# A new table of planned times for the dense pass of a four-layer graph network

### Which function is being tuned?

```python
edge_index = jnp.stack([src, dst])
x = _layernorm(x + _L0_gnn_ref(x, edge_index, edge_weight, ...), axis=-1)   # gated weights, graph convolution
x = _layernorm(x + _L1_gnn_ref(x, edge_index, ...), axis=-1)                # max, min, mean, std over edges
x = _layernorm(x + _L2_gnn_ref(x, edge_index, edge_type_8, ...), axis=-1)   # attention, then norm, GELU FFN, norm
x = _layernorm(x + _L3_gnn_ref(x, edge_weight, src, dst, ...), axis=-1)     # max of messages, ReLU MLP
return x
```

### What was edited?

Every entry of the table `AT` gets a new planned time and `PERIOD` goes from 10.9 to 10.3. The steps themselves, their waits and their buffers are the same.

```diff
-    AT = (0, 4, 4.9, 5.6, 8.3, 9.6, 11.1, 12.3, 22, 13.1, 14.3, 15, 15.8, 17, 21.7, 18.5, 19.8, 21.3, 23.1, 25, 36.4, 33.6,
-          34.5, 35.2, 39.9, 40.7, 43.2, 45.1, 47.6, 48.5, 49.7, 52.3, 54.7, 60.6, 63.4, 64.9, 65.7, 76.5, 76.3, 78.8, 81.1,
-          84.3, 86.3, 88.2, 89.4, 91.9, 92.8, 95.2, 96.9, 98.2, 13.2, 9.7, 14.5, 18.1, 18.3)
-    PERIOD = 10.9
+    AT = (0, 5.9, 6.7, 7.4, 10, 10.8, 12.3, 13.5, 20.8, 14.3, 15.5, 17.2, 18, 19.2, 20.5, 20.5, 21.4, 22.3, 23.7, 25.7, 36.3,
+          32.8, 33.9, 35.1, 36.7, 40.2, 42.5, 43.6, 44.7, 46.9, 47.9, 50.3, 52.6, 59, 62.8, 65.6, 69, 75.7, 75.3, 76.2, 78.5,
+          82.6, 83.4, 84.7, 86.1, 87, 88.7, 91.2, 94.6, 95.9, 14.4, 10, 3.3, 9.8, 10.4)
+    PERIOD = 10.3
```

### What does the profiler show before the change?

The page is one execution under the profiler, slowest core; times in us unless marked ns, Lnnn a source line. Parts: engine busy times, 40 slices in busy tenths (PEclk is TensorE's granted clock), DMA queues, the critical chain, the costliest instruction groups (busy, mean ns, idle before and its releaser), DMA issues. The chain is left out here.

```text
span 3546.2 us, 54394 instructions
## 1 busy us (share of the span) xinstructions
PE 3009.0 (85%) x11490; PEld 2015.8 (57%) x11490; DVE 2721.1 (77%) x6900; ACT 2286.8 (64%) x5259; POOL 2503.0 (71%) x2721
## 2 busy tenths in 40 slices
PE   7314999999999977999699999969999997777776
PEld 4202555555555546777599999945555554344343
DVE  4683999999999966877589999959999998233322
ACT  4202999999999976777334333439999998333333
POOL 5776999999999976777344444436666674677776
PEclk9656999999999998999899999989999999888887
DMA  8202445454444433444233333322332221232221
GB/s 280 64 2 63 167 172 175 175 175 170 173 171 173 175 120 102 124 119 124 88 105 107 115 110 113 113 66 77 86 86 86 83 82 55 83 87 83 85 78 53
DMA packets 262118, 404.65 MB, mean 114 GB/s; under 512 B 61938, under 2 KB 104135, under 8 KB 262033
## 3 DMA queue, kind: packets, MB, share of 16 engines
q1 hardware_dynamic: 204920, 304.18, 26.1%
q0 software_dynamic: 44032, 73.90, 8.1%
q10 hardware_dynamic: 13081, 25.69, 2.2%
HBM read 213.15 MB, written 194.37 MB: 115 GB/s over the span
## 5 line engine op out<-in xcount | busy, mean ns | idle before, releaser
L217 POOL TENSOR_TENSOR dn_rstd<-dn_var,w_minus_half 128x4 f32<-128x4 f32 x294 | 303.2, 1035 | 17.9 <-DVE dn_var L202 14.9
L1524 POOL DMA_INDIRECT p_src<-table_x,e_src x196 | 214.6, 1095 | 86.3 <-issue 53.3
L609 POOL DMA_INDIRECT scratch_node_row<-o_own,e_out x196 | 194.7, 993 | 90.5 <-issue 62.5
L1324 PEld LDWEIGHTS d_pair<-w_gru_both,d_xT 128*128 128x128 f32 x784 | 193.6, 328 | 95.6 <-ACT d_xT L1362 93.5
L2358 POOL DMA_INDIRECT out_rows<-m_x,e_out_first x196 | 197.1, 1006 | 62.7 <-issue 58.5
L1324 PE MATMUL d_pair<-w_gru_both,d_xT 128*128 128x256 f32 x784 | 225.7, 432 | 16.9 <-ACT d_xT L1362 14.4
L1524 POOL DMA_INDIRECT m_src<-table_x,e_src_first x196 | 190.5, 972 | 70.2 <-issue 46.9
L1557 POOL DMA_INDIRECT g_src<-scratch_wide,e_src x196 | 191.8, 978 | 61.1 <-issue 44.4
L1524 POOL DMA_INDIRECT a_src<-table_x,e_src x196 | 200.6, 1023 | 47.8 <-issue 37.3
L1837 POOL TENSOR_TENSOR pn_rstd<-pn_var,w_minus_half 128x4 f32<-128x4 f32 x49 | 51.0, 1041 | 256.9 <-DVE pn_var L202 256.9
L1566 POOL DMA_INDIRECT g_own<-in_x,e_dst x196 | 201.7, 1029 | 37.8 <-issue 37.8
(11 more groups left out here) (486 smaller groups left out, 9755.2 us busy)
## 6 DMA issues: line engine op xcount, KB each, us to landing
table_x<-d_x SPq DMA_DIRECT2D x294, 256.0 KB, 2.8
d_x<-in_x_wide SPq DMA_DIRECT2D x97, 262.0 KB
scratch_wide<-d_x SPq DMA_DIRECT2D x97, 262.0 KB, 2.2
out_rows<-d_x SPq DMA_DIRECT2D x97, 256.0 KB
s_x<-in_x ACTq DMA_DIRECT2D x31, 768.0 KB, 5.7
table_x<-g_x SPq DMA_DIRECT2D x49, 256.0 KB, 2.1
scratch_post<-g_post SPq DMA_DIRECT2D x49, 256.0 KB, 2.3
p_rc<-scratch_rcount SPq DMA_DIRECT2D x49, 256.0 KB, 3.6
```

What stands on the lines that cost most here:

```text
L217: pool.tensor_tensor(self.rstd[s][:], self.var[s][:], minus_half[:], ALU.pow).then_inc(self.rooted[s], 1)
L609: pool.indirect_dma_start(out=D["node_row"], out_offset=bass.IndirectOffsetOnAxis(ap=Ed.out[:, t:t + 1], axis=0), in_=self.own[:, t, :], i ...
L1324: mm = pe.matmul(pair[s][:, 2 * t * P:2 * (t + 1) * P], xT[s][:, t:GROUP:TPG], W.gru_both[:], start=True, stop=True, skip_group_check=True)
L1524: pool.indirect_dma_start(out=self.rows[s][:, t * P:(t + 1) * P], out_offset=None, in_=self.table, in_offset=bass.IndirectOffsetOnAxis(ap= ...
```

### How fast was the old version?

| | before |
|---|---|
| time, median of 3 (lowest to highest) | 3550.75 us (3549.93 to 3558.47) |
| time of the profiled execution | 3547.97 us |
| span of the profiled execution | 3546.2 us |
| mean granted TensorE clock | 0.923 |
| window 600 to 700 us (dense pass): busy TensorE matmul / VectorE / ScalarE / GpSimd | 96.88 / 96.37 / 94.78 / 95.68 us |
| same window: granted clock, DMA share | 1.00, 0.49 |
| window 350 to 450 us: the same four | 92.98 / 95.40 / 90.28 / 94.18 us |
| window 1200 to 1300 us: the same four | 92.41 / 88.75 / 89.65 / 89.09 us |

### What happened to the run time?

The kernel needs nearly the same time, 0.46% more.

| | before | after |
|---|---|---|
| median | 3550.21 us (3547.85 to 3559.3, 10 runs) | 3567.08 us (3563.26 to 3576.48, 10 runs) |
| ratio | | 1.0046, 95% interval 1.0034 to 1.0058 |
| span of the profiled execution | 3546.2 us | 3567.1 us |

The changed kernel is slower by about 17 us. The predicted 3555 us was 12 us too low; the range of 3541 to 3572 us held the time, but the case given most weight, within 0.3%, was not the one that came: the time moved by 0.46%.

A forecast was written before the change was run, and what follows sets the result against it. GpSimd was taken to bound the dense pass at 9.95 us per group. Steady state 0, start about +5 us and drain 0 took 3550.75 us to a predicted 3555 us, range 3541 to 3572.

The forecast's parts named there:

- the case given most weight, within 0.3%: Whole kernel: the time stays within 0.3% of the kernel before; chance 0.55, against faster 0.20 and slower 0.25.
- The bound: Dense pass: GpSimd bounds each group of rows at 9.95 us, with nearly no wait for another engine.
- the steady state: Dense pass, per group: GpSimd's ten steps are only permuted, so their sum stays 9.95 us if inputs come in time; 0 us.
- The start: Before the dense pass's first root: a scatter's landing and a load's landing, 2.2 to 2.8 us each, about +5 us, once.
- The drain: End of the dense pass: it crosses as many rounds as before, 0 within 2 us.
- a case in which an input comes late: Dense pass: should one of the 0.2 us margins fail, 98 groups of 0.15 us give 3570 us.
- The faster end: Fill and drain lose waits of over 1 us per group and GpSimd's spans shrink a little: 3538 us; chance of faster 0.20.

### Why was the prediction right in its range and wrong in its cause?

**The main cause.** The kernel got slower, 3550.21 to 3567.08 us, because 42 gathers of GpSimd, the engine that sets the pace, were held by an add on VectorE: 1.55 to 1.56 us in place of 1.04, 21.5 us in all. The prediction had nothing of this.

**The bound was right.** The prediction said that GpSimd sets the pace of the dense pass, 9.95 us per group, with no wait that a new order could take away. After the change no wait of GpSimd for another engine shows from 600 to 1200 us, only 22.6 us ahead of gathers, all issue. The shorter planned period of 10.3 in place of 10.9 brought nothing as such, and ScalarE's shorter wait for roots (26.8 to 8.3 us) did not shorten the group.

**The failed step is the steady state.** The prediction put it at 0 us, on the ground that a queue whose steps are only permuted keeps its sum as long as inputs come in time. The inputs did come in time. The sum did not stay. In the new order the gather of step FIND1 on GpSimd starts within 0.10 us of step BIAS on VectorE, an add with both inputs in SBUF. When BIAS was ahead by 0.03 us or more, the gather was held: 42 x 0.51 = 21.5 us. Three changes to the new kernel show it. With only this gather and the 0.2 us copy ahead of it swapped, no gather was held, and the kernel took 3541.0 us, 0.37% under the kernel before run beside it (3556.76 us; interval 0.26 to 0.48%). With the order left alone and one of BIAS's two SBUF inputs taken from PSUM, none was held either (3546.09 us, ratio 0.9973, to 1.0046 for the changed kernel). With the gather 0.12 us later, all 90 were held: 3598.0 us, ratio 1.0121. What failed is the assumption that a duration belongs to an operation; it also depends on what the other engine runs beside it.

The stretch from the first ROOT4 (a group's last root) to the last gather grew by 18.8 us and not by 21.5. Apart from the held gathers the new order is a little quicker: with the two steps swapped, a group takes 9.89 us and the same stretch is 3.3 us shorter than in the kernel before (887.8 against 891.1 us). Why is not shown.

**Why every second group.** BIAS and the gather both start 2.3 us after the same root (ROOT1), one by way of ScalarE's scale, the other by way of a root and a copy. In one of the two buffer slots the scale starts 1.04 us after the root, and BIAS is ahead (803.25 against 803.28). In the other it starts 1.12 us after it, and BIAS is ahead by 0.01 us only (813.69 against 813.70). The hold does not make this turn: with BIAS on one SBUF input, where no gather is held, the scale comes 1.04 and 1.12 us after the root by turns just the same. What makes the slots differ is not shown.

**The start was about right.** The prediction charged about 5 us because the first root now stands behind the copy WIDEN and so behind the landing of all scatters and of a load. GpSimd stood 2.95 us for that load, and the first root came 3.3 us later (39.3 us after the prelude's last gather, the one ahead of the pass, and not 35.9). With LOAD_MORE and WIDEN one group later again it came at 35.9 us, but only 1.0 us of that was left at the end of the dense pass. Another 1.8 us came up to the first ROOT4. Three roots on the way met BIAS as well and took 1.49 us against 1.05 for their like, but that is not the reason: with BIAS on one SBUF input they took 1.05 us, and the first ROOT4 came at the same time (114.6 us after the prelude's last gather). These 1.8 us stay open.

**The drain was mis-sized.** It was taken as unchanged within 2 us; from the last gather to the last ROOT4 it went from 55.1 to 47.6 us, and to 47.6 to 48.6 us in the four variants. The new table places the steps of one group between FIND0 and ROOT4 closer together (76.8 planned, 82 before), which fits, but no run tests it alone.

**The sum.** In the traces the dense pass grew by 5.1 us up to its first ROOT4, by 18.8 us from there to its last gather, and by -7.5 us from there to its last ROOT4: 16.4 us, against 16.9 us between the medians. The spans differ by 20.9 us; from the last ROOT4 to the end, work that the table doesn't touch, the two traces took 2217.7 and 2222.9 us, and the four others 2219.5 to 2223.4 us. This part was not explained.

**Direction and range held by luck.** The late start, the quicker groups and the shorter drain together make the kernel faster, as the two versions in which no gather is held show (3541.0 and 3546.09 us against 3556.76 us); only the held gathers, which the prediction did not have, made it slower. The range reached up to 3572 us for a case in which an input comes late and 98 groups lose 0.15 us each (3570 us). That came near in size and was another mechanism: no input was late. The faster end named at 3538 us, a shorter drain and slightly shorter GpSimd spans, had what the version with the two steps swapped then showed.

### What carries over to other kernels?

When one engine is full, a new order can gain little in its queue (9.95 to 9.89 us per group at best here), but it can lengthen it: look at what runs on VectorE beside each GpSimd operation, and keep VectorE instructions with two SBUF inputs from starting just ahead of a gather on a GpSimd that sets the pace. After a reorder compare the minimum, median and maximum of each group of instructions, not the waits alone; a maximum half above the median, in every second group, was the sign of the collision here. A table of planned times should carry the ranges in which two engines may not start together: moving the gather by 0.15 us one way or 0.12 us the other decided between 3541 and 3598 us here.

### What did the runs show of the hardware?

- A gather on GpSimd that starts 0.03 to 0.21 us behind a VectorE add with two SBUF inputs (128x512, 0.69 us) ends 0.91 us after that add: it takes 1.56 us at 0.03 us, 1.43 to 1.48 us at 0.13 to 0.16 us and 1.40 us at 0.21 us. With one SBUF input it takes 1.04 us. At a distance of 0.016 to 0.020 us by the records it went either way, 41 times held and 30 times not.
- The hold isn't symmetric. The Trainium skill, "SBUF — State Buffer", section "SBUF: two separate sides", says that whichever starts first keeps the port for the whole instruction. With the gather and the copy swapped, the gather was first by about 0.1 us and BIAS, the add, took 0.69 to 0.70 us; where both started together BIAS took 0.74 us. It never waited for the end of a gather. In the kernel before, BIAS started in the middle of a root (809.77 in 809.37 to 810.37) and took 0.69 us, and the root 1.00 us. So for these GpSimd operations the traces agree with that statement of the Trainium skill only in one direction, with VectorE first.
- A 128x4 root on GpSimd is held in the same way: LAST_ROOT, started 0.11 us after BIAS, took 1.49 us and not 1.05, three times in the first groups of the changed kernel, and never over 1056 ns when BIAS had one SBUF input.
